# Mask rows queued behind all expert weights, Toeplitz rows in eight chunks, ternary steps in finer pieces

### Which function is being tuned?

```
x = x + conv(ctx, ctx, layernorm(x))      # per head: outer products k_i v_j of 8 channels, causal convolution
                                          # with ssm_kernel plus D times them, contracted with the query
x = x + experts(layernorm(x))             # 16 routed (top 2 of sigmoid(x wa), renormalised) and 2 shared;
                                          # expert: w2(gelu(g x + gb) * (w1 x + b1)) + b2
x = x + attention(layernorm(x), ctx)      # 16 heads of 8, queries from x, keys and values from ctx, mask
w1, w2 = ternary(W_fc), ternary(W_proj)   # groups of 64: scale = mean |w|, q = clip(round(w / scale), -1, 1) * scale
x = x + rms_norm(relu(layernorm(x) @ w1.T) ** 2) @ w2.T
```

### What does the change do?

Five things move. The Toeplitz rows come in eight chunks, one per pair of heads, ahead of `ctx` and `small`. The mask rows (`aug_dram`, `qs`, `kz`) are sent when all expert weights have been issued. The first normalisation stands ahead of what needs `small`, and the D term's inputs behind four scalings; its addition to `x_all` goes from VectorE to GpSimd. In the second block the second half is normalised ahead of the first split. The ternary steps work on pieces of 512 columns, two steps in an iteration, on either side of `weigh`; mean and floor are one instruction; ScalarE's rounding comes in eight pieces of 512 from expert 2 on.

```diff
-TERNARY = {
-    6: (("magnitude", 0),), 7: (("total", 0, 0),), 8: (("total", 0, 1),), 9: (("magnitude", 1),),
-    10: (("total", 1, 0),), 11: (("total", 1, 1),), 12: (("above", 0, 0),), 13: (("above", 0, 1),),
-    14: (("above", 1, 0),), 15: (("above", 1, 1),),
+TERNARY_EARLY = {
+    6: ("magnitude", 0, 0, 2), 7: ("magnitude", 0, 1, 2), 8: ("total", 0, 1, 4), 9: ("total", 0, 3, 4), 10: ("magnitude", 1, 1, 2),
+    11: ("total", 1, 1, 4), 12: ("total", 1, 3, 4), 13: ("above", 0, 1, 4), 14: ("above", 0, 3, 4), 15: ("above", 1, 1, 4), 16: ("above", 1, 3, 4),
 }
-TERNARY_SHORT = {8: (("mean", 0),), 9: (("floor", 0),), 10: (("limit", 0),), 11: (("mean", 1),), 12: (("floor", 1),), 13: (("limit", 1),)}
+TERNARY_LATE = {
+    7: ("total", 0, 0, 4), 8: ("total", 0, 2, 4), 9: ("magnitude", 1, 0, 2), 10: ("total", 1, 0, 4), 11: ("total", 1, 2, 4),
+    12: ("above", 0, 0, 4), 13: ("above", 0, 2, 4), 14: ("above", 1, 0, 4), 15: ("above", 1, 2, 4),
+}
+TERNARY_SHORT = {10: ("mean", 0, 0, 1), 11: ("limit", 0, 0, 1), 13: ("mean", 1, 0, 1), 14: ("limit", 1, 0, 1)}
+T_PIECES = 4
...
-            toeplitz_load(0)
+            for c in range(CONV_PAIRS):
+                toeplitz_load(c)
+            sp.dma_start(ctx[:, :], a["ctx"]).then_inc(ctx_in, DMA)
             sp.dma_start(small[:, :], a["small"]).then_inc(small_in, DMA)
-            sp.dma_start(ctx[:, :], a["ctx"]).then_inc(ctx_in, DMA)
-            toeplitz_load(1)
-            toeplitz_load(2)
-            toeplitz_load(3)
             for j in range(WS):
                 weights_load(j)
...
-            for j in range(WR, WR + 2):
+            for j in range(WR, NE):
                 weights_load(j)
             sp.wait_ge(aug_step, AUG_STEPS)
...
-            weights_load(WR + 2)
-
             sp.wait_ge(kz_clear, 2)
...
-            for j in range(WR + 3, NE):
-                weights_load(j)
 
             sp.wait_ge(k_parts, 1)
             spill(sp, kpart, att_k_dram, k_spilled)
...
             pool.wait_ge(ctx_t_in, DMA)
-            pool.wait_ge(d_in_ok, 1)
+            pool.wait_ge(xn_ok, 2)
...
-            for j in range(WS):
+            weights_low(0)
+            pool.wait_ge(d_ok, 1)
+            x_flat = x_all[:, :, :].rearrange("p b l -> p (b l)")
+            nc.gpsimd.tensor_tensor(x_flat, x_flat, rest[:, 1, :], ALU.add).then_inc(d_added, 1)
+            for j in range(1, WS):
                 weights_low(j)
...
-                if 4 <= j < 8:
+                if 2 <= j < 2 + 2 * T_PIECES:
 
                     act.wait_ge(t_in, 2 * DMA)
-                    n = j - 4
-                    half = slice(NW // 2 * (n % 2), NW // 2 * (n % 2) + NW // 2)
-                    nc.scalar.copy(t_w[:, n // 2, half], t_raw[:, n // 2, half]).then_inc(t_rounded, 1)
+                    m, n = divmod(j - 2, T_PIECES)
+                    cols = slice(NW // T_PIECES * n, NW // T_PIECES * (n + 1))
+                    nc.scalar.copy(t_w[:, m, cols], t_raw[:, m, cols]).then_inc(t_rounded, 1)
...
+            for b in range(B):
+                norm_apply(dve, 0, b)
+            def conv_scale(m):
...
+            for m in range(4):
+                conv_scale(m)
+            dve.wait_ge(ctx_in, DMA)
+            dve.wait_ge(xn_ok, 2)
+            nc.vector.tensor_tensor(rest[:, 0, :], xn[:, :, :].rearrange("p b l -> p (b l)"), ctx[:, :], ALU.mult).then_inc(d_in_ok, 1)
             dve.wait_ge(small_in, DMA)
             dve.wait_ge(head_ok, 1)
...
-            dve.wait_ge(d_ok, 1)
-            x_flat = x_all[:, :, :].rearrange("p b l -> p (b l)")
-            nc.vector.tensor_tensor(x_flat, x_flat, rest[:, 1, :], ALU.add).then_inc(d_added, 1)
             conv_scale(7)
...
+            norm_apply(dve, 1, 1)
             split_first(0)
-            norm_apply(dve, 1, 1)
             split_first(1)
...
                 elif name == "mean":
-                    ins = nc.vector.tensor_scalar(scale, total, 1.0 / GROUP, None, ALU.mult)
-                elif name == "floor":
-                    ins = nc.vector.tensor_scalar(scale, scale, 1e-8, None, ALU.max)
+                    ins = nc.vector.tensor_scalar(scale, total, 1.0 / GROUP, 1e-8, ALU.mult, ALU.max)
...
+                if j in TERNARY_SHORT:
+                    ternary(*TERNARY_SHORT[j])
+                if j in TERNARY_EARLY:
+                    ternary(*TERNARY_EARLY[j])
                 weigh(j)
...
-                for plan in (TERNARY, TERNARY_SHORT):
-                    for step in plan.get(j, ()):
-                        ternary(*step)
+                if j in TERNARY_LATE:
+                    ternary(*TERNARY_LATE[j])
```

More of the change, by code:

```diff
@@ L58 @@
 MASK_AT = (MAX_AT + 2 * PARTS, MAX_AT + 2 * PARTS + NSLOT)
-TH = H // 4
+TH = 2
 CONV_HEADS = tuple(4 * q + 2 * half + e for half in range(2) for q in range(4) for e in range(2))
@@ L94 @@
 FOLD_PIECES = 2
-TERNARY = {
-    6: (("magnitude", 0),), 7: (("total", 0, 0),), 8: (("total", 0, 1),), 9: (("magnitude", 1),),
-    10: (("total", 1, 0),), 11: (("total", 1, 1),), 12: (("above", 0, 0),), 13: (("above", 0, 1),),
-    14: (("above", 1, 0),), 15: (("above", 1, 1),),
-}
-TERNARY_SHORT = {8: (("mean", 0),), 9: (("floor", 0),), 10: (("limit", 0),), 11: (("mean", 1),), 12: (("floor", 1),), 13: (("limit", 1),)}
-T_STEPS = sum(len(steps) for plan in (TERNARY, TERNARY_SHORT) for steps in plan.values()) + 4
+TERNARY_EARLY = {
+    6: ("magnitude", 0, 0, 2), 7: ("magnitude", 0, 1, 2), 8: ("total", 0, 1, 4), 9: ("total", 0, 3, 4), 10: ("magnitude", 1, 1, 2),
+    11: ("total", 1, 1, 4), 12: ("total", 1, 3, 4), 13: ("above", 0, 1, 4), 14: ("above", 0, 3, 4), 15: ("above", 1, 1, 4), 16: ("above", 1, 3, 4),
+}
+TERNARY_LATE = {
[4 more added lines that the diff above has]
+T_PIECES = 4
+T_STEPS = len(TERNARY_EARLY) + len(TERNARY_LATE) + len(TERNARY_SHORT) + 4
 OUT_BANK = (4, 5)
@@ L277, in build_in @@
         sem(n) for n in ("ctx_in", "x_in", "pick_in", "ctx_t_in", "small_in", "bv_in", "b2_in", "mrow_in", "mask_in"))
-    toep_in = [sem(f"toep_in{c}") for c in range(H // TH)]
+    toep_in = [sem(f"toep_in{c}") for c in range(CONV_PAIRS)]
     w_in = [sem(f"w_in{n}") for n in range(WR)]
@@ L368, in outputs_read, with t_piece @@
         eng.wait_ge(weighed, max(n for n, (what, _) in enumerate(ADDS) if what == j) + 1)
-    def t_half(m, half=None):
-        n = slice(0, NG) if half is None else slice(NG // 2 * half, NG // 2 * half + NG // 2)
+    def t_piece(m, at=0, pieces=1):
+        n = slice(NG // pieces * at, NG // pieces * (at + 1))
         c = slice(n.start * GROUP, n.stop * GROUP)
@@ L411, in _ @@
             sp.dma_start(bv[:, :], a["bv"].rearrange("(o c) -> o c", o=1)).then_inc(bv_in, DMA)
+            sp.dma_start(mask_all[:, :], a["mask_rows"]).then_inc(mask_in, DMA)
             sp.dma_start(b2[CT:CT + NE, :], a["b2"]).then_inc(b2_in, DMA)
-            sp.dma_start(mask_all[:, :], a["mask_rows"]).then_inc(mask_in, DMA)
             for j in range(WS, WR):
@@ L548, in _ @@
                 for half in range(2):
-                    by_group, scale = t_half(m, half)[2], t_half(m, half)[4]
+                    by_group, scale = t_piece(m, half, 2)[2], t_piece(m, half, 2)[4]
                     nc.gpsimd.tensor_tensor(by_group, by_group, over_groups(scale), ALU.mult).then_inc(t_scaled, 1)
@@ L783, in _ @@
                 norm_mean(dve, 0, b)
[L784 to L788, removed]
             for b in range(B):
                 norm_apply(dve, 0, b)
-            dve.wait_ge(ctx_in, DMA)
-            dve.wait_ge(xn_ok, 2)
-            nc.vector.tensor_tensor(rest[:, 0, :], xn[:, :, :].rearrange("p b l -> p (b l)"), ctx[:, :], ALU.mult).then_inc(d_in_ok, 1)
             def conv_scale(m):
@@ L802, in _ @@
                 conv_scale(m)
+            dve.wait_ge(ctx_in, DMA)
+            dve.wait_ge(xn_ok, 2)
+            nc.vector.tensor_tensor(rest[:, 0, :], xn[:, :, :].rearrange("p b l -> p (b l)"), ctx[:, :], ALU.mult).then_inc(d_in_ok, 1)
+            dve.wait_ge(small_in, DMA)
+            dve.wait_ge(head_ok, 1)
+            nc.vector.tensor_tensor(head_d[:, :], head_of[:, :], dcol, ALU.mult).then_inc(head_ok, 1)
+            dve.wait_ge(head_ok, 2)
+            nc.vector.tensor_copy(spread_d[:, :, :], head_d[:, :].rearrange("p (h o) -> p h o", o=1).broadcast_to([P, H, HD])).then_inc(head_ok, 1)
             dve.wait_ge(count_ok, 1)
@@ L918, in _, with ternary @@
             nc.vector.tensor_copy(cfull[CT:P, :], bank[CT:P, 6, 0:T]).then_inc(cfull_ok, 1)
-            def ternary(name, m, part=None):
-                mag, w, by_group, total, scale, limit = t_half(m, part)
+            def ternary(name, m, at=0, pieces=1):
+                mag, w, by_group, total, scale, limit = t_piece(m, at, pieces)
                 dve.wait_ge(t_step, t_steps[0])
                 if name == "magnitude":
-                    dve.wait_ge(t_rounded, 2 * m + 2)
-                    if m:
-                        dve.wait_ge(t_rounded, 4)
```

(5 more changed lines are left out.)

### Where does the old version spend its time?

The page is one execution under the profiler, slowest core; times in us unless marked ns, Lnnn a source line. Parts: engine busy times, 40 slices in busy tenths (PEclk is TensorE's granted clock), DMA queues, the critical chain, the costliest instruction groups (busy, mean ns, idle before and its releaser), DMA issues.

```text
span 166.4 us, 3807 instructions; the slowest of 8 cores (158.7 to 166.4 us)
## 1 busy us (share of the span) xinstructions
PE 137.5 (83%) x1054; PEld 100.0 (60%) x1054; DVE 108.9 (65%) x227; ACT 96.7 (58%) x186; POOL 71.4 (43%) x119
## 2 busy tenths in 40 slices
PE   6999997689999209999996529999799998699862
PEld 4676764579989209999875416455344333578651
DVE  3846175436555003699999694788777898775972
ACT  6764952279626058766420404536988899866840
POOL 3009297863754037899610980142233420100730
PEclk9999999999999855999999975899999999999995
DMA  5999949920632821548121000000000000000001
GB/s 136 242 301 309 319 180 299 278 77 4 188 106 51 178 106 31 164 125 236 33 87 63 33 0 0 0 4 0 0 4 2 2 4 0 6 0 0 0 0 65
DMA packets 5801, 15.12 MB, mean 91 GB/s; under 512 B 678, under 2 KB 1973, under 8 KB 5429
## 3 DMA queue, kind: packets, MB, share of 16 engines
q1 hardware_dynamic: 5781, 14.88, 30.2%
HBM read 14.21 MB, written 0.67 MB: 89 GB/s over the span
## 4 chain that ended last, share of the span: by engine, by line
PE 45%; issue 14%; DVE 14%; DMA 10%; ACT 9%; SPq 6%; DVEq 1%; ACTq 0%
PE bank L1188 8%; PE bank L1226 5%; PE bank L1295 5%; DMA w_raw<-in_experts 5%; PE bank L1280 5%; DMA small<-in_small 4%; PE bank L1320 4%; PE bank L1342 3%; PE bank L1099 3%; SPq L426 2%; DVE xn L345 2%; ACT work L712 2%; DVE x_all L875 2%; SPq L438 2%; PE bank L1097 2%
## 5 line engine op out<-in xcount | busy, mean ns | idle before, releaser
L488 POOL TENSOR_TENSOR w_low<-w_raw,w_high 128x512 fp32r<-128x512 f32 x18 | 22.9, 1280 | 20.8 <-ACT w_high L583 20.5
L1226 PE MATMUL bank<-w_raw,y 128*128 128x256 f32 x72 | 19.9, 402 | 8.7 <-ACT scaled_out L657 7.1
L991 DVE TENSOR_REDUCE mx<-bank 128x2 f32<-128x512 f32 x32 | 21.1, 688 | 7.0 <-PE bank L1295 6.6
L1188 PE MATMUL bank<-x_high,w_high 128*128 128x256 f32 x72 | 23.5, 326 | 0.1
L1188 PE MATMUL bank<-x_high,w_low 128*128 128x256 f32 x72 | 20.9, 290 | 0.0
L1188 PE MATMUL bank<-x_low,w_high 128*128 128x256 f32 x72 | 20.9, 290 | 0.0
L1226 PEld LDWEIGHTS bank<-w_raw,y 128*128 128x128 f32 x72 | 13.3, 203 | 10.9 <-issue 9.6
L712 ACT ACTIVATE work<-bank 128x512 f32<-128x512 f32 x32 | 17.3, 603 | 2.0 <-PE bank L1320 1.5
L865 DVE SCALAR_TENSOR_TENSOR y<-bank,small,gl 128x256 f32<-128x256 f32 x18 | 8.6, 480 | 14.1 <-ACT gl L638 8.3
L1078 PE MATMUL bank<-warm 128*128 128x256 bf16 x63 | 16.2, 296 | 1.6 <-DVE warm L763 1.6
L1079 PE MATMUL bank<-warm 128*128 128x256 bf16 x63 | 16.1, 296 | 0.0
(11 more groups left out here) (194 smaller groups left out, 308.4 us busy)
## 6 DMA issues: line engine op xcount, KB each, us to landing
w_raw<-in_experts SPq DMA_DIRECT2D x18, 384.0 KB, 8.0
front<-in_toeplitz SPq DMA_DIRECT2D x4, 512.0 KB, 9.4
front<-in_w_fc SPq DMA_DIRECT2D x1, 1024.0 KB, 5.6
front<-in_w_proj SPq DMA_DIRECT2D x1, 1024.0 KB, 9.5
pick_q<-in_pick_q SPq DMA_DIRECT2D x1, 576.0 KB, 10.4
att_k_dram<-kpart SPq DMA_DIRECT2D x3, 128.0 KB, 3.6
kz<-att_k_dram SPq DMA_DIRECT2D x2, 192.0 KB
ctx_t<-in_ctx_t SPq DMA_DIRECT2D x1, 256.0 KB, 3.3
```

Source lines behind the costliest of these rows:

```text
L488: nc.gpsimd.tensor_tensor(w_low[:, s, :], w_raw[:, j % WR, 0:WU], w_high[:, s, :].bitcast(F32), ALU.subtract).then_inc(w_low_ok, 1)
L991: nc.vector.tensor_reduce(mx[:, u, i % KB, :, i // KB], bank[:, g % 3, :].rearrange("p (e s) -> p e s", e=2), AX_X, ALU.max).then_inc(redu ...
L1188: mm = nc.tensor.matmul(o, w[:, j % WS, c], xs[:, k, :], start=(k == 0 and n == 0), stop=(k == KB - 1 and n == 2))
L1226: mm = nc.tensor.matmul(o, y[:, j % 3, P * b:P * b + P], w_raw[:, j % WR, WU:WE], start=(j != 1 and (b == 0 or j in HELPED)), stop=(j >= S ...
```

### How long did it take before?

| | |
|---|---|
| median of 3 runs | 168.77 us (168.09 to 169.82) |
| profiled execution | 168.21 us, span of its slowest core (core 5) 166.4 us |
| spans of the eight cores | 158.7 to 166.4 us |
| busy in core 5 | PE 83%, DVE 65%, ACT 58%, POOL 43% |
| DMA | 15.12 MB, of it 14.21 MB read from HBM |

### What happened to the run time?

New time over old: 0.9413, so faster.

The changed kernel takes 159.09 us (median of 4 runs, 158.49 to 160.01) against 169.23 us (168.09 to 169.82) for the kernel before on the same chip: ratio 0.9413, 95% interval 0.934 to 0.9486. It lies inside the forecast range, 2 us above the forecast time. In some executions of these kernels cores are held at a mean granted clock of 0.80 to 0.87 and the time is a few per cent longer; the times here are of executions without this, and for the kernel that had none (the mask rows put back) the cores that kept their clock are compared.

The account below looks back on a forecast made before the run. PE paces the expert loop until about 55 us, then expert 10's weight load stalls it; VectorE is 95% busy from expert 6. 158.7 - 2 - 3 - 1.5 = 152.2, plus 1.8 is 154, plus 3 is 157 us; range 153 to 162.

Parts of the forecast that it names:

- the main cause: Expert loop, core 5: expert 10's weights, queued behind 23 small mask-row transfers, hold the chain for 7.81 us.
- the front: Before the first logits matmul: earlier query normalisation and the D term's addition leaving VectorE were to save 3 us.
- the gain of the ternary steps: Expert loop from expert 6: halving VectorE's 1.2 us steps, with two short steps fewer, was to give back 1.5 us.
- the margin for the keys: Behind expert 10: mask rows and keys come 23 us later, near 86 us, ahead of first maxima near 92; called thin.
- the allowance for uneven cores: End of the kernel: 3 us added for uneven loads and clock on the slowest of eight cores.
- Reading the stall from the spread of the cores: Expert loop: moving mask rows behind all weights brings core 5 to core 2's 158.7 us, then takes 2 us from both.
- the D term's move: In the front: its addition leaves VectorE, freeing 1.6 us before the last scaling, of which 1 us counts.
- The rival: Expert loop: loads land in 7.8 us, iterations of about 4 us for eight experts cost 14 us, 171 us; slower 0.03.

Follow-up runs that it names:

- The front alone: Kernel before with only eight Toeplitz chunks ahead of ctx and small, earlier first normalisation, D term's addition on GpSimd, second normalisation ahead of the first split: 167.34 us.

### Why was the prediction right?

The forecast was 157 us in a range of 153 to 162; 159.09 us was measured. The direction and the main cause held; of the smaller terms the front was a little short, the gain of the ternary steps did not come, and the margin for the keys, which had been called thin, did not hold. That the total came so near is partly luck, as the allowance for uneven cores covered most of what the ternary steps and the keys missed.

**The main cause.** Before the change SyncE's single queue held the weights of expert 10 (counted from 0) behind 23 small transfers of mask rows. On the slowest core that load was issued at 52.2 us and landed 7.8 us later, no engine computed from 56 to 60 us, and TensorE came back at its lower clock (granted 0.50). Moving the mask rows behind all weights, with nothing else changed, took the kernel from 169.2 and 170.3 us to 161.2 us (ratio 0.9515, 0.9349 to 0.9681). Undoing only that in the changed kernel brought the wait back: its slowest cores that kept their clock then ended at 162.5 to 164.4 us instead of 156.7 to 158.2 us. The front alone (167.3 us) and the ternary steps alone (167.6 and 167.7 us) each came only some 2 us below the kernel before, on one and two executions.

**Reading the stall from the spread of the cores: right.** The argument was that core 2, at 158.7 us, ran the same program with a wait of 2 us where core 5, at 166.4 us, had the long one, so the change would give back the 7.7 us between them and the last 2 us, 9.7 in all. The loop from logits to statistics shrank from 58.8 to 49.5 us on the slowest core, by 9.3 us, and from 51.3 to 49.6 us on core 2, by 1.7 us. With only the mask rows moved, where the argument gives 156.7 us, the eight cores ended at 156.7 to 158.4 us.

**The front: mechanism right, size off.** 3 us were forecast, 2.2 us came (1.3 to 3.6 us when each core is compared with itself). The queries are normalised by 9.4 us instead of 11.2, but PE now runs its first two convolutions up to about 10.5 us and starts spreading the queries 0.9 us earlier, not 1.5 to 2. The second group of row sums starts at 24.3 us instead of 26.2, which adds the 1 us that the D term's move was to bring.

**The finer ternary steps: this step failed.** They were to give back 1.5 us because VectorE, 95% busy, was taken as what paced the experts, and steps cut in halves were to relieve it. The loop with the old steps and no stall takes 49.3 to 49.6 us, with the new ones 49.5 to 49.6 us. That VectorE paces is true of the end of the loop: fed in time, PE is busy 15.9 of the 16 us from 52 to 68 us with the old steps, but from 68 to 86 us VectorE is busy 17.4 of 18 us, and the chain runs through its steps from about 67 us on. What failed is the relief. In the changed kernel's core 0 the chain is on VectorE's steps from 63 us on, and there are more of them to do: all ternary steps of the loop took 15.5 us before and 17.2 us after. The four short steps save (4.1 to 1.8 us), but the halved totals and comparisons take 0.67 to 0.70 us each where whole ones took 1.20 (9.7 to 11.0 us in all), and four magnitude pieces took 4.4 us where two whole ones took 1.7. Nor do the gains add up: alone, with the stall still there, the finer steps came some 2 us below the kernel before in their two executions, with the stall gone they gave nothing, and the sum counted both in full.

That the magnitude pieces of 1024 columns, at 0.77 to 1.42 us, were slower than a whole one at 0.68 us fits a wait for GpSimd, which was busy 7.98 of the 8 us from 56 to 64, where the second and third lie. The first, at 1.42 us, began 0.16 us behind a GpSimd subtraction; with the ternary steps alone, one that began 0.03 us ahead of such a subtraction took 0.43 us, and the subtraction took 1.53 us instead of the usual 1.28. The Trainium skill, SBUF — State Buffer, on who interferes with whom, says that VectorE in its two-port modes and GpSimd lock each other out for a whole instruction. The trace agrees in these cases, but no run here takes GpSimd away, so this stays an explanation.

**The keys: the margin did not hold.** Mask rows and keys were put at 23 us behind expert 10, near 86 us, ahead of the attention's first maxima near 92. On the slowest core they came 32 us behind it, at 95.5 us, and PE waited 3.5 us. The estimate of 23 us leaves no room for a long landing of the last transfers; the six transfers that stack the keys, reading them back from DRAM, landed 11.3 us after the last issue. Their issue, from 80.6 to 84.6 us, was as late as on core 5 of the kernel before (80.5 to 84.5 us), where the stall had held it up; on core 2 of that kernel it began at 72.8 us, as no mask rows stood ahead of it there. Busy shares of core 5 before already showed the slow landing, as the transfers ran on at 90 falling to 49 GB/s until 94 us. It was hidden then, because the maxima started only at 104.3 us. With the keys sent ahead of the mask rows no core waited and the median was 158.2 us against 159.9 us for the changed kernel on the same chip. The 3 us allowed for uneven cores happened to cover this. Without them the forecast was 154 us, and the misses add up to 5.3 us: 0.4 in the loop's stall, 1.5 for the ternary steps, 0.8 in the front, 3.0 for the keys, less 0.4 behind them, which makes the 159.3 us of the profiled execution.

The slowest core's sum closes: 166.4 - 9.3 (loop) - 2.2 (front) + 3.0 (statistics to maxima) - 0.4 (behind it) = 157.5 us.

**The rival did not come.** The slower case had each load land in 7.8 us once it is issued as its slot comes free. In the changed kernel the median landing is 3.4 us on the slowest core, and the waits for weights are 1.6 us in sum on the worst one.

### What carries over to other kernels?

Where cores that run the same program end at different times, compare them first: the fastest is a measurement of the kernel with less of the wait. In a single issue queue, place a transfer by when its data is needed, and behind everything that it would hold up; then look at what is now last in the queue, and count its landing by the time in which its transfers really ran, not by its issue. Cutting an engine's work into pieces relieves it only if the pieces cost less together: add up all of them, and judge them on the loop as it runs once the larger stall is gone, as two gains found in the kernel with the stall need not add up.

### What did the runs show of the hardware that was not expected?

The stacking transfers of the keys ran slowly for long. Stretches of core 3 of the changed kernel while the keys are stacked:

```profile
88.00:90.00 2.00, 2.00 (x7) 1.31 (x7) 0.95 (x3) 0.56 (x2) 0.00 (x0) 0.50 0.17 70
90.00:92.00 2.00, 1.60 (x11) 1.30 (x11) 1.27 (x4) 0.98 (x3) 0.00 (x0) 0.63 0.13 53
92.00:94.00 2.00, 0.36 (x4) 0.10 (x1) 0.00 (x0) 1.46 (x5) 0.00 (x0) 1.00 0.13 53
```

A DMA share of 0.13 is as much as two of sixteen engines, at 53 GB/s, where the weights ran at 150 to 190 GB/s. The Trainium skill, DMA: Bandwidth & Descriptors, in its section on why a DMA increments its semaphore by 16, says that a transfer is spread over the largest number of engines, up to 16, that divides the slowest dimension of both sides; four of the six stacking reads have 3 or 2 there. The trace's share agrees with that. No run here gave them another shape.

In the kernel before, the weights of expert 10 were issued at 52.18 us on core 5 and landed 7.81 us later; on core 7 they were issued at 52.06 us, with the next loads behind them at the same distances, and landed 4.28 us later. The two cores ended at 166.4 and 161.2 us. This variation between cores, and not the order alone, made much of the spread of 158.7 to 166.4 us; what sets it stays open.
